# A ViT layer with Nyström attention: the peak of A without its row sums, one normalisation of h on GpSimd, constants on ScalarE, and another TensorE order for two tiles

**Profiler page.** One profiled execution on the slowest core, in us unless ns is written; L12 is line 12 of the kernel. 1 busy time (PEld: TensorE's weight loads), 2 busy tenths in 40 slices (PEclk: granted clock), 3 DMA queues, 4 the chain that ended last, 5 costly groups with the idle time before them and its releaser, 6 DMA issues.

```text
span 145.7 us, 6862 instructions
## 1 busy us (share of the span) xinstructions
PE 131.6 (90%) x2898; PEld 109.7 (75%) x2898; DVE 121.4 (83%) x338; ACT 102.1 (70%) x304; POOL 21.2 (15%) x45
## 2 busy tenths in 40 slices
PE   5979969898999879999999999999997796898883
PEld 3638656663664569999999999999997575697662
DVE  0044999999889599999999999999999988978651
ACT  1516183939463899999999999999988857534430
POOL 7863603063000000000000000000000033011000
PEclk9999999999999986999999999999999999999999
DMA  4993000000000000000000000000000000000000
GB/s 145 368 329 134 0 0 7 0 4 2 0 4 0 0 4 4 4 4 0 9 0 0 0 0 0 0 0 0 7 4 0 4 7 0 0 4 8 8 8 18
DMA packets 2531, 3.97 MB, mean 27 GB/s; under 512 B 923, under 2 KB 1298, under 8 KB 2512
## 3 DMA queue, kind: packets, MB, share of 16 engines
q1 hardware_dynamic: 2018, 2.89, 5.9%
q10 hardware_dynamic: 494, 0.80, 1.6%
HBM read 3.55 MB, written 0.14 MB: 25 GB/s over the span
## 4 chain that ended last, share of the span: by engine, by line
DVE 55%; PE 20%; issue 10%; ACT 6%; DMA 5%; POOL 1%; ACTq 1%; DVEq 0%; POOLq 0%
DVE bd L270 12%; DVE qbd L270 11%; DVE q L774 6%; DVE x L764 5%; DMA p<-p_dram 5%; DVE score L678 3%; PE ps L1219 2%; DVE e L696 2%; PE ps L1239 2%; PE ps L1257 1%; ACT bd L429 1%; PE ps L961 1%; PE ps L1262 1%; PE ps L1256 1%; PE ps L1009 1%
## 5 line engine op out<-in xcount | busy, mean ns | idle before, releaser
L429 ACT ACTIVATE bd<-x,cst 119x272 f16<-119x272 f16 (+1 forms) x63 | 30.7, 532 | 1.3 <-DVE x L764 0.6
L270 DVE TENSOR_TENSOR bd<-x,blocks 119x1360 f16<-119x1360 f16 (+1 forms) x35 | 30.4, 867 | 0.1
L1119 PE MATMUL ps<-q,qbd 119*128 119x34 f16 (+1 forms) x960 | 29.1, 178 | 0.0
L1119 PE MATMUL ps<-x,bd 119*128 119x34 f16 (+1 forms) x960 | 27.8, 180 | 0.9 <-DVE bd L270 0.9
L1119 PEld LDWEIGHTS ps<-x,bd 119*128 119x128 f16 (+1 forms) x960 | 27.3, 97 | 1.2 <-DVE bd L270 1.2
L1119 PEld LDWEIGHTS ps<-q,qbd 119*128 119x128 f16 (+1 forms) x960 | 27.6, 96 | 0.0
L429 ACT ACTIVATE qbd<-q,cst 119x272 f16<-119x272 f16 (+1 forms) x54 | 26.4, 533 | 0.4
L270 DVE TENSOR_TENSOR qbd<-q,blocks 119x1360 f16<-119x1360 f16 (+1 forms) x30 | 26.1, 877 | 0.0
L370 POOL TENSOR_TENSOR rstd<-powarg,exponent 119x1 f32<-119x1 f32 (+1 forms) x5 | 3.8, 752 | 95.3 <-DVE powarg L852 95.3
L1104 PE MATMUL ps<-units,times 119*128 119x170 f16 (+1 forms) x60 | 14.2, 237 | 0.2 <-DVE x L758 0.2
L1098 PE MATMUL ps<-x,times 119*128 119x136 f16 (+1 forms) x70 | 10.2, 228 | 0.0
(11 more groups left out here) (150 smaller groups left out, 274.7 us busy)
## 6 DMA issues: line engine op xcount, KB each, us to landing
x_sb<-x_l_dram SPq DMA_DIRECT2D x4, 357.0 KB, 6.2
p<-p_dram ACTq DMA_DIRECT2D x1, 320.0 KB, 7.0
cst<-cst_dram ACTq DMA_DIRECT2D x1, 303.5 KB, 3.8
p<-p_dram SPq DMA_DIRECT2D x1, 256.0 KB, 8.3
x_sb<-x_l_dram SPq DMA_DIRECT2D x1, 204.0 KB, 7.8
p<-p_dram SPq DMA_DIRECT2D x1, 192.0 KB, 2.6
p<-p_dram ACTq DMA_DIRECT2D x1, 130.5 KB, 5.5
wz<-p_dram SPq DMA_DIRECT2D x1, 128.0 KB
```

What stands on the lines that cost most here:

```text
L270: return engine_tt(dst[r, t, :, :, 0:n * ROWS].rearrange("p s h (g c) -> p (s h) g c", c=ROWS), src[r, t].rearrange("p s h c -> p (s h) c" ...
L429: last = nc.scalar.activation(dst[r, t, :, :, ROWS * g:ROWS * g + ROWS].rearrange("p s h c -> p (s h) c"), src[r, t].rearrange("p s h c -> ...
L1119: last = mm(out, spread_parts[r, t, i, k, :], parts[r, t, :, k, :], start=False, stop=(k == HEADS - 1 and i + j == 2))
```

**Starting point.**

| | before |
|---|---|
| median of 3 runs | 149.46 us (147.86 to 153.38) |
| the profiled execution's own time | 147.77 us |
| its span, granted clock of TensorE | 145.7 us, 0.988 |
| busy: PE, PEld, DVE, ACT, POOL | 131.6, 109.7, 121.4, 102.1, 21.2 us |
| chain that ended last | DVE 55%, PE 20%, issue 10%, ACT 6%, DMA 5% |

**Task.**

```python
h = patches(x) @ W.T + b                       # 32 x 16 x 64
xn = layernorm(layernorm(h)) * g + beta
q, k, v = split(pad(xn) @ w_qkv)               # 8 heads of 32
A = softmax(q * scale @ k.T)                   # attn1 = attn2 = attn3: one landmark is one row
def _pinv(a, iters=6):
    col = max(abs(a).sum(axis=-1))             # the largest row sum, over all images and heads
    row = max(abs(a).sum(axis=-2))             # the largest column sum, likewise
    z = a.T / (col * row)
    for _ in range(iters):
        az = a @ z
        z = 0.25 * z @ (13 * I - az @ (15 * I - az @ (7 * I - az)))
    return z
out = (A @ pinv(A)) @ (A @ v) + conv33(v)
h = h + layernorm(h) + out @ w_out + b_out
h = h + moe(layernorm(h))                      # 8 experts, the best 2 summed
```

**Change tried.**

- The largest row sum of A is no longer computed: rows of a softmax sum to one, so `peaks` holds only column sums, and the product with 1/S takes the place of the product of the two maxima. A maximum goes through one row of one transpose.
- `h2`, the plain layer norm of h, is made by GpSimd in `base_of`, not by VectorE in `normalise`.
- `times`, `twice` and `onehot` are made by ScalarE ahead of its stages, not by VectorE.
- On TensorE, the embedding of tile 1 comes ahead of the turn of tile 0, in the place of two idle products; the product of the value and output weights comes after k and q of tile 0, and v of tile 0 after the scores of tile 0. ScalarE copies the product (now in bank 6) after q and k of tile 0.
- One of four idle products behind the transpose of the peaks is gone.

```diff
 
         fills = [("exponent", exponent[:], -0.5), ("xnT", xnT[:], 0.0), ("p65", p65[D:, 0:col65["wg"][0]], 0.0),
                  ("wvo", wvo[D:, :], 0.0), ("units", units[:, :, 0, :], 0.0), ("units", units[:, :, HEADS + 1, :], 0.0), ("kT", kT[:], 0.0),
-                 ("peaks", peaks[:], 0.0), ("ones2", ones2[:], S ** -0.5), ("zero", zero[:], 0.0),
+                 ("peaks", peaks[:], 0.0), ("ones1", ones1[:], 1.0 / S), ("zero", zero[:], 0.0),
                  ("bd", bd[:, 0:TILES - 1, :, :, RMAX:], 0.0), ("bd", bd[:, TILES - 1, :, :, R[-1]:], 0.0),
                  ("b2", b2[:], 0.0), ("pickT", pickT[:], 0.0), ("pickTb", pickTb[:], 0.0),
                  ("zn", zn[:, :, :, D - 1:D], 1.0), ("wz", wz[D:, 0:EXPERTS], 0.0), ("wlast", wlast[:], 0.0),
...
                 r = slice(0, R[t])
                 if t == 0:
                     pool.wait_ge(p119_loaded, 16)
-                pool.wait_ge(xc_ready, 2 * (t + 1))
+                pool.wait_ge(rstd_ready, t + 1)
+                nc.gpsimd.tensor_scalar(h2[r, t, :], h[r, t, :], moments[r, t, 0:1], rstd[r, t, 0:1], ALU.subtract, ALU.mult
+                                        ).then_inc(base_step, 1)
                 nc.gpsimd.tensor_tensor(base[r, t, :], h[r, t, :], v119("bout")[r, :],
                                         ALU.add).then_inc(base_step, 1)
-                pool.wait_ge(base_step, t + 1)
+                pool.wait_ge(base_step, 2 * t + 2)
                 nc.gpsimd.tensor_tensor(base[r, t, :], base[r, t, :], h2[r, t, :],
                                         ALU.add).then_inc(base_ready, 1)
 
...
 
                 nc.scalar.activation(units[:, n, 1:HEADS + 1], const("eye", RMAX)[:, None, :].broadcast_to([RMAX, HEADS, ROWS]),
                                      ACT.Copy, scale=factor * S / 7.5).then_inc(units_ready, 1)
-            act.wait_ge(pool_setup, filled("wvo"))
-            act.wait_ge(wvo_done, 1)
-            nc.scalar.copy(wvo[0:D, :], bank(B_WVO, D, HEADS * D)).then_inc(wvo_ready, 1)
+            for n, factor in enumerate((S, -3.5 * S, -3.375 * S)):
+                nc.scalar.activation(times[:, n, :], ident, ACT.Copy, scale=factor).then_inc(times_ready, 1)
+            for half in range(2):
+                rows = slice(D * half, D * half + D)
+                nc.scalar.copy(twice[rows, :], ident[rows, rows]).then_inc(twice_ready, 1)
+            nc.scalar.copy(onehot[:, :, :], ident[:, 0:EXPERTS][:, :, None].broadcast_to([128, EXPERTS, HIDDEN])
+                           ).then_inc(onehot_ready, 1)
+
+            def wvo_out():
+                act.wait_ge(pool_setup, filled("wvo"))
+                act.wait_ge(wvo_done, 1)
+                nc.scalar.copy(wvo[0:D, :], bank(B_WVO, D, HEADS * D)).then_inc(wvo_ready, 1)
+
             for s in range(TILES + 2):
                 if s < TILES:
                     turned(s)
...
                     q_k_out(s)
                 if s >= 2:
                     turned_a(s - 2)
+                if s == 0:
+                    wvo_out()
                 if s < TILES:
                     v_out(s)
 
...
                 nc.vector.tensor_copy(blocks16[:, :], const("blocks", RMAX)).then_inc(setup_done, 1)
                 ts(unit16[:, :], const("eye", RMAX), 0.0, None, ALU.is_gt).then_inc(setup_done, 1)
 
-            def other_constants():
-                nc.vector.tensor_copy(onehot[:, :, :],
-                                      ident[:, 0:EXPERTS][:, :, None].broadcast_to([128, EXPERTS, HIDDEN])).then_inc(setup_done, 1)
-                tt(twice[:, :], ident[:, 0:D], ident[:, D:], ALU.add).then_inc(setup_done, 1)
-                for n, factor in enumerate((S, -3.5 * S, -3.375 * S)):
-                    ts(times[:, n, :], ident, factor, None, ALU.mult).then_inc(setup_done, 1)
-
             def embed(t):
                 r = slice(0, R[t])
                 if t == 0:
...
                 r = slice(0, R[t])
                 dve.wait_ge(rstd_ready, t + 1)
                 ts(xc[r, t, :], h[r, t, :], moments[r, t, 0:1], rstd[r, t, 1:2], ALU.subtract, ALU.mult
-                   ).then_inc(xc_ready, 1)
-                ts(h2[r, t, :], h[r, t, :], moments[r, t, 0:1], rstd[r, t, 0:1], ALU.subtract, ALU.mult
                    ).then_inc(xc_ready, 1)
 
             def scores_out(t):
...
                 own(nc.vector.reciprocal(rz[r, p, :], z[r, p, :]))
                 own(tt(e[r, p], e[r, p], rz[r, p, :, None].broadcast_to([R[t], HEADS, ROWS]), ALU.mult))
                 tt(a[r, t], e[r, p], wsym, ALU.mult).then_inc(a_ready, 1)
-                own(nc.vector.tensor_reduce(z[r, p, :], e[r, p], AX, ALU.add))
-                dve.wait_ge(a_ready, 2 * t + 1)
+                dve.wait_ge(a_ready, t + 1)
                 nc.vector.tensor_copy(a16[r, t, 0], a[r, t]).then_inc(ah_ready, 1)
-                nc.vector.tensor_reduce(peaks[r, 0, t:t + 1], z[r, p, :], AX, ALU.max).then_inc(a_ready, 1)
 
             def spread_a(t):
                 r = slice(0, R[t])
...
                 t0 = tiles[0]
                 pads = colw[0:rows, t0:t0 + n, :, 0:1].rearrange("p t h c -> p (t h) c")
                 own(ts(pads, pads, PADS ** -0.5, None, ALU.mult))
-                own(nc.vector.tensor_reduce(peaks[0:rows, 1, t0:t0 + n],
+                own(nc.vector.tensor_reduce(peaks[0:rows, t0:t0 + n],
                                             colw[0:rows, t0:t0 + n].rearrange("p t h c -> p t (h c)"),
                                             AX, ALU.max))
 
...
                     scores_out(s - 1)
                 if s + 1 < TILES:
                     normalise(s + 1)
-                if s == 0:
-                    other_constants()
                 if 1 <= s <= TILES:
                     if s == 1:
                         dve.wait_ge(pool_setup, filled("peaks"))
                     softmax(s - 1)
 
             dve.wait_ge(cols_ready, TILES - 1)
-            dve.wait_ge(a_ready, 2 * TILES)
             column_peaks(range(TILES - 1), PER_TILE)
             dve.wait_ge(cols_ready, TILES)
             column_peaks([TILES - 1], BLOCKS[-1])
-            nc.vector.tensor_reduce(peak[:, :], peaks[:, :, :], AX, ALU.max).then_inc(peak_ready, 1)
+            nc.vector.tensor_reduce(peak[:, :], peaks[:, :], AX, ALU.max).then_inc(peak_ready, 1)
             dve.wait_ge(peakT_done, 1)
-            own(nc.vector.tensor_reduce(peak2[:, :], bank(B_PEAK, 2, RMAX), AX, ALU.max))
-            ts(peakd[:, :], ident[0:2, 0:2], peak2[:, 0:1], None, ALU.mult).then_inc(peakd_ready, 1)
+            nc.vector.tensor_reduce(peak1[:, :], bank(B_PEAK, 1, PER_TILE), AX, ALU.max).then_inc(peak1_ready, 1)
             dve.wait_ge(peakb_done, 1)
-            own(nc.vector.tensor_reduce(scale[:, :], bank(B_PEAK, RMAX, 2), AX, ALU.mult))
-            nc.vector.reciprocal(rscale[:, :], scale[:, :]).then_inc(scale_ready, 1)
+            nc.vector.reciprocal(rscale[:, :], bank(B_PEAK, RMAX, 1)).then_inc(scale_ready, 1)
 
             def start_x(t):
 
...
                 last.then_inc(emb_done, 1)
 
             def turn(t):
-                pe.wait_ge(xc_ready, 2 * t + 1)
+                pe.wait_ge(xc_ready, t + 1)
                 if t == 0:
                     pe.wait_ge(cst_loaded, 16)
                 if t >= 1:
...
                 nc.tensor.transpose(bank(B_XT, D, R[t]), xc[0:R[t], t, :], ident[0:R[t], 0:R[t]]
                                     ).then_inc(xt_done, 1)
 
-            def project(t):
+            def project_k_q(t):
                 cols = xnT[:, OFF[t]:OFF[t] + R[t]]
                 pe.wait_ge(xnT_ready, t + 1)
                 if t == 0:
                     pe.wait_ge(p65_loaded, 16)
-                    pe.wait_ge(pool_setup, filled("wvo"))
                 if t >= 1:
                     pe.wait_ge(qk_ready, 5 * t)
                 for c in range(2):
...
                     at = AT_Q + c * R[t]
                     last = mm(ps[:, B_Q, at:at + R[t]], wqk[:, c, :], cols, start=True, stop=True)
                 last.then_inc(q_done, 1)
-                if t == 0:
+
+            def project_v(t):
+                cols = xnT[:, OFF[t]:OFF[t] + R[t]]
+                if t == 0:
+                    pe.wait_ge(pool_setup, filled("wvo"))
                     pe.wait_ge(wvo_ready, 1)
                 if t >= 1:
                     pe.wait_ge(v_ready, t)
...
 
             def gram(t):
                 r = slice(0, R[t])
-                pe.wait_ge(a_ready, 2 * t + 1)
+                pe.wait_ge(a_ready, t + 1)
                 if t >= 1:
                     pe.wait_ge(cols_ready, t)
                 pe.wait_ge(emb_read, min(t + 4, TILES))
...
             pe.wait_ge(pool_setup, filled("xnT"))
             keep_clock_up(2)
             embed(0)
-            keep_clock_up(2)
-            w_v_w_out()
+            embed(1)
             for s in range(TILES + 2):
                 if s == 0:
                     turn(0)
-                if s + 1 < TILES:
+                    project_k_q(0)
```

(34 more changed lines are left out.)

**Forecast.** No single engine was taken to bound the scores and softmax stages, only round trips per tile; the squarings from about 52 us stay untouched. Gains 0.65 + 0.3 + 0.3, about 1.25 us off some 148 to 149.5, gave 147.2 us (145.1 to 149.4).

**After the run.** Change in run time: +2.2%.

The change made the kernel slower. Four executions took 151.68 to 152.78 us (median 152.37); the kernel before, beside them, had a median of 149.49 us. The ratio is 1.0225, with a 95% interval of 1.013 to 1.032. Executions of one and the same kernel lay up to 9 us apart here, so a ratio counts only those near the fastest of each kernel; a profile is one execution.

A forecast was written before the change was run, and what follows sets the result against it.

The forecast's parts named there:

- way to a slower kernel: Start on PE: v, k, q, v and embed in line behind the first scores; delay over 1 us passes on, about 150.5 us.
- k of tile 1: On PE, k of tile 1 was expected near 18 us instead of 16.82.
- a shift of the front: Squarings run back to back from about 52 us, untouched; what the front gains or loses should reach the end nearly whole.
- The exp of tile 1: Stage after exp of tile 0: DVE's maxima hold it by about 0.65 us, which lighter softmax and earlier exp can return.
- The later stages: Stages of scores and softmax after the one DVE holds: perhaps 0.3 us gained together.
- The end: Before the first scaling: 0.28 us sum leaves tile 4's way, peak's chain is shorter; about 0.3 us gained.
- The table load on ACT: Beside the scale at 49.79 us: load ends at 49.71, moves only with tile 4, and limits the peak's saving.

**Why the prediction was wrong.**

It said 147.2 us (145.1 to 149.4), a gain of about 1.25 us, and gave slower by over 2% a chance of 0.06. The kernel took 152.37 us, 2.25% slower (1.3 to 3.2%): slower beyond the noise, though whether by more than 2% the interval leaves open.

**The main cause.** Two products that nobody reads stood ahead of the product of the value weights, and the change replaced them by the embedding of tile 1. Without them TensorE pauses for 0.48 us before the embedding of tile 1 and for 0.56 us before the turn of tile 0, and its granted clock falls from 1.00 to 0.50 from 9.5 to 19.7 us. All its work there takes nearly twice as long: an embedding 2.66 instead of 1.36 us. The exp of tile 0 starts at 22.18 instead of 18.82 us, and the first tile is scaled 3.70 us later; what follows takes as long as before (96.1 and 95.9 us). The kernel before with only these two products taken out was 2.14% slower (1.2 to 3.1%); its clock too was at 0.50 for some 10 us, though behind another pause, a wait of 3.25 us for data. The kernel after with one of them back kept the clock at 1.00 in the front and scaled its first tile at 48.90 instead of 53.53 us.

**The step that failed.** The prediction read the diff of TensorE's order as an exchange of places, and priced only the places: v, k, q and the embeddings in line. The two products that left stand nowhere in its sum: they were put at nothing, without a reason. So the exp of tile 0, forecast a few tenths before 18.82 us, came 3.36 us after it. Its way to a slower kernel (about 150.5 us) was that v, k, q, v and an embedding stand in one line behind the first scores and delay k of tile 1; that had the right direction with the wrong cause. With one unread product back, k of tile 1 started at 17.72 us (18 was forecast, for the new order at full clock) and the exp of tile 0 at 17.56 us. The line does cost something: from the exp of tile 0 to that of tile 1 the new order takes 6.87 us, the old order with the rest of the change 6.27. But the exp of tile 0 is 0.85 us earlier with one product back, and the front 0.22 us shorter than with the old order; with both back, in an execution with a slower start, the front was 0.39 us longer. So the order by itself was worth less than half a microsecond either way in these profiles, beside 4.6 us. In the kernel after k of tile 1 started at 22.33 us, and that was the clock.

**How far a shift of the front carries.** The forecast was that a shift of the front arrives at the end nearly whole. For the kernel after that was right: 3.70 us of the 3.9 us of span are from before the first scaling. In profiles where the clock fell late it didn't hold (below).

**The terms of the gain, read where the clock stayed up.** Three were forecast.
- The exp of tile 1 was to come 0.65 us earlier. It came at 24.43 us (one unread product back) and at 24.68 us (old order) against 25.26 us: 0.83 and 0.58 us. That was right.
- The later stages were to give 0.3 us. From the exp of tile 1 to that of tile 4 the kernel before took 18.00 us and these two 18.10 and 18.07 us. Only the stage before the exp of tile 4 gave 0.2 us (4.80 instead of 5.00 us), and one collision took it back. A subtraction of 520 columns on GpSimd (1.28 us) holds a VectorE instruction that runs beside it until it is itself at its end. Before, that was a product over e (1.37 instead of 0.30 us), 1.25 us after the exp of tile 2. With more work on GpSimd ahead of it, the subtraction now comes later in the same stage and holds the low part of A (1.67 instead of 0.30 us), closer to the maxima. From the exp of tile 2 to that of tile 3 the stage takes 6.75 us instead of 6.52. This is read from the traces; no run changed it alone. The Trainium skill (GPSIMD Engine Reference, Key points) says that GpSimd shares its SBUF interfaces with VectorE and contends with instructions that have two inputs in SBUF; the stretched ones are such, and the trace agrees.
- The end was to give 0.3 us. From the exp of tile 4 to the first scaling it took 6.37 instead of 6.57 us: 0.20 us. The table load on ACT did bound it, as forecast: it ended at 53.41 us, the scale was there at 53.10.

Together the front with the clock up is 0.7 us (old order) to 0.9 us (one unread product back) shorter. The forecast gain of 1.25 us was thus somewhat high, but that is an error of 0.3 to 0.5 us beside the 4.6 us that the clock cost in the front.

**What stays open.** With the unread products back the executions weren't steadily faster than the kernel before. One of them back gave a ratio of 1.010 (0.997 to 1.023), both 0.9915 (0.983 to 1.000), and that from the few fastest of eleven executions whose median was 152.44 us. So the cure is shown in the front, and not in the time of the whole kernel in the new order. In all three profiles with products back in the new order the clock fell in the last third, between 110 and 140 us, and the rest of the span took 99.0 to 102.4 instead of 96 us. The instructions there are the same. The new order isn't needed for such a fall: in the profile of the kernel before without its two products the clock was down between 117 and 125 us. Whether the earlier front makes these falls likelier, or chance did, no run here decides; executions of the kernel before near 153.5 us had a mean clock of 0.944 too, and no profile of one was taken. Open too are two of the four executions of the kernel after: they took 152.69 and 152.78 us with a mean clock of 0.987 and 0.988, in which a fall to 0.50 for 10 us has no place (the profiled one had 0.954), and no trace of them was kept.

**What to carry to other kernels.**

Before an unread product or any filler on TensorE is removed or replaced, read the granted clock of the stretch behind it, and put the price of the lower clock on the whole stretch that would run at it: it can be far above all that the change moves. Judge such a change by the granted clock and the time of a milestone (here the first scaling), since clock falls elsewhere hide it in the total; and report the total beside it. And when work moves to GpSimd, look at what its later instructions will now run against.

**What the runs showed of the hardware.**

- In the kernel after, the clock fell to 0.50 at 9.5 us behind pauses of 0.48 and 0.56 us, and stayed there for 10 us, though TensorE was busy without a gap from 10.4 us on. With one product of about 1 us in the first of them it stayed at 1.00. A single pause doesn't decide it: the kernel before has one of 0.79 us, up to 9.37 us, and stayed at 1.00. All three profiles of kernels without an unread product there (two of them of the kernel after) show the fall between 8.4 and 9.5 us, and none of the five of kernels with one or two (one of these has an untrustworthy record, as the next point says).
- The recorded clock isn't the real one at the start. In every profile it reads 1.00 at 2 to 5 us, where a pass of an unread product takes about 1.06 us; after 6.6 us in the kernel before such a pass takes 0.59 us. In one execution of the kernel after with both products back it read 1.00 from 0 to 50 us, yet the four passes of the two products took 3.58 us, and in another execution of the same kernel 1.94 us, and the embedding of tile 0 took 2.66 us, as at 0.50. The Trainium skill (TensorE: Matmul & The Clock Gate, Seeing it yourself) warns that clock events in traces on trn2 can't be fully trusted; this case agrees. It may be why two executions of the kernel after took 152.7 us with a mean clock near 0.988, which is not shown.
- A VectorE instruction with two inputs from SBUF that ran beside a GpSimd subtraction of 1.28 us took 1.37 to 1.68 us instead of 0.30, in every profile, and ended 0.16 us after the subtraction in those of the kernels before and after.
